# A GNN kernel on one core: where GpSimd waits for the rows it gathers

**Profile.** One profiled execution on the slowest core, in us unless ns is written; L12 is line 12 of the kernel. 1 busy time (PEld: TensorE's weight loads), 2 busy tenths in 40 slices (PEclk: granted clock), 3 DMA queues, 4 the chain that ended last, 5 costly groups with the idle time before them and its releaser, 6 DMA issues. The chain is left out here.

```text
span 6654.1 us, 60476 instructions
## 1 busy us (share of the span) xinstructions
PE 3255.9 (49%) x14685; PEld 2293.0 (34%) x14685; DVE 2193.3 (33%) x5075; ACT 1125.8 (17%) x2416; POOL 3207.3 (48%) x3406
## 2 busy tenths in 40 slices
PE   5444477747773445543353335633334256234353
PEld 3333355534452233332332322223334222233343
DVE  3112222322223223411121114423348544233485
ACT  0000122222222111100010002300114323001053
POOL 4664566446643665366546652066630420666302
PEclk7666676767776667665575557766667677666676
DMA  2111333323332332211131127944434489444343
GB/s 60 47 46 34 79 101 100 93 66 100 102 99 73 94 93 69 106 45 46 42 126 47 46 60 308 408 118 126 128 103 117 137 322 394 117 127 129 99 130 104
DMA packets 600928, 772.14 MB, mean 116 GB/s; under 512 B 89734, under 2 KB 507000, under 8 KB 588064
## 3 DMA queue, kind: packets, MB, share of 16 engines
q1 hardware_dynamic: 480000, 492.16, 22.0%
q0 software_dynamic: 120608, 276.12, 15.6%
HBM read 416.10 MB, written 351.82 MB: 115 GB/s over the span
## 5 line engine op out<-in xcount | busy, mean ns | idle before, releaser
L449 POOL DMA_INDIRECT arena<-table,idx_s x3128 | 2986.5, 955 | 2487.2 <-issue 887.8
L717 PE MATMUL ps<-arena,work 128*128 x4160 | 940.1, 363 | 906.9 <-issue 853.4
L717 PEld LDWEIGHTS ps<-arena,work 128*128 128x128 f32 x4160 | 786.5, 261 | 1163.7 <-issue 1162.0
L431 DVE TENSOR_SCALAR work<-iota_row,dl_s,w_s 128x128 f32<-128x128 f32 x1248 | 347.3, 356 | 446.5 <-remote 330.9
L1897 PE MATMUL ps<-ident,onehot 128*128 128x128 f32 x832 | 193.6, 377 | 614.1 <-DVE onehot L427 385.6
L1857 DVE TENSOR_TENSOR arena<-arena,ps 128x128 f32<-128x128 f32 x832 | 183.8, 282 | 822.1 <-remote 623.2
L427 DVE TENSOR_TENSOR work<-ps,dl_s 128x512 f32<-128x512 f32 x208 | 137.4, 688 | 948.2 <-remote 652.7
L888 DVE SCALAR_TENSOR_TENSOR arena<-ps,vecs,arena 128x256 f32<-128x256 f32 x208 | 100.6, 484 | 965.3 <-ACT arena L867 497.1
L1908 PE MATMUL ps<-arena 128*128 x1664 | 331.4, 363 | 168.3 <-issue 108.7
L1908 PEld LDWEIGHTS ps<-arena 128*128 128x128 f32 x1664 | 298.2, 269 | 201.4 <-issue 198.9
L1897 PEld LDWEIGHTS ps<-ident,onehot 128*128 128x128 f32 x832 | 135.2, 194 | 645.8 <-DVE onehot L427 402.3
(11 more groups left out here) (329 smaller groups left out, 4077.5 us busy)
## 6 DMA issues: line engine op xcount, KB each, us to landing
table<-arena SPq DMA_DIRECT2D x96, 2048.0 KB
values<-arena SPq DMA_DIRECT2D x832, 64.0 KB
arena<-values SPq DMA_DIRECT2D x208, 256.0 KB
arena<-table,idx_s POOLq DMA_INDIRECT x3128
arena<-edge_times SPq DMA_DIRECT2D x208, 128.0 KB
edge_part<-arena SPq DMA_DIRECT2D x208, 128.0 KB
table<-arena SPq DMA_DIRECT2D x50, 512.0 KB
arena<-edge_part SPq DMA_DIRECT2D x98, 256.0 KB
```

The lines of the kernel that those rows point to most:

```text
L431: is_dst = dve.tensor_scalar(home[:, at + c, :], iota, dl_s[:, ds(j + c, 1)], weight[:, ds(j + c, 1)], ALU.is_equal, ALU.mult)
L449: pool.indirect_dma_start(ring[:, ds(t % RING * 2 * H, width)], None, tab, bass.IndirectOffsetOnAxis(ap=idx_s[:, t:t + 1], axis=0)).then_i ...
L717: mm = pe.matmul(accf[:, ds(b, P)], o, ring[:, ds(slot, H)], start=False, stop=False, skip_group_check=True)
```

**Old kernel.**

- median of 3 runs: 6669.53 us (6668.03 to 6680.55)
- profiled execution, own time: 6655.79 us
- its span: 6654.1 us
- GpSimd busy: 3207.3 us, of it 2986.5 us in 3128 gathers
- TensorE busy: 3255.9 us
- mean granted TensorE clock: 0.673

**Reference program.**

```python
# first network, three layers: weighted mean over incoming edges
msg = e_w[:, None] * h[src]
agg = jax.ops.segment_sum(msg, dst, num_segments=N)
# second: an MLP on node and edge features, summed over incoming edges
combined = jnp.concatenate([x[row], ef], axis=1)
msg = jax.nn.relu(combined @ Wn1 + bn1) @ Wn2 + bn2
# third, two layers: one matrix for each of 8 relations
msg = xt[src, etypes]
# fourth, two layers: attention scores over 8 heads, a matrix for each of 32 edge types
kw = kT[src, :, etype]
m = vT[src, :, etype]
a = jnp.einsum('ehd,ehd->eh', kw, q[dst]) * pri[:, etype].T / SQRT_D
```

**Modification.**

`gathers` gets a number `rest`. A quad whose number (counted from one) divides by `rest` is now handed over right behind its own four gathers, so that GpSimd issues nothing until they have landed; the other quads are still handed over one quad later. `rest` is 4 in general and 2 in the edge and score passes.

```diff
-        def gathers(pool, tab, width, freed, joins=None):
+        def gathers(pool, tab, width, freed, joins=None, rest=4):
+
+            handed = [0]
...
-                if t % 4 == 3 and t >= 7:
-                    hand_over(t // 4 - 1)
-            for k in range((EDGE_TILES - 4) // 4, TILE_QUADS):
+                if t % 4 == 3:
+                    done = t // 4 + 1
+                    for k in range(handed[0], done if done % rest == 0 else done - 1):
+                        hand_over(k)
+                        handed[0] = k + 1
+            for k in range(handed[0], TILE_QUADS):
                 hand_over(k)
...
-                    gathers(pool, tab, H, freed)
+                    gathers(pool, tab, H, freed, rest=2 if edges else 4)
...
-                    gathers(pool, table, H, freed, joins)
+                    gathers(pool, table, H, freed, joins, rest=4)
...
-                        gathers(pool, table32, 2 * H, freed)
+                        gathers(pool, table32, 2 * H, freed, rest=2)
```

**Predicted.** The prediction took the consumers to bound the passes. Pauses of 526 us, less 714 us of old waits and 173 us of tails, gave -361 us; it chose a gain of 200 us, so 6470 us, range 6370 to 6590 us.

**After the run.** The kernel now needs 2.4% less time.

| | before | after |
|---|---|---|
| median | 6668.78 us (4 runs) | 6509.19 us (6506.1 to 6513.11, 4 runs) |
| span of the profiled execution | 6654.1 us | 6510.3 us |
| GpSimd busy in gathers | 2986.5 us | 2991.6 us |
| mean granted TensorE clock | 0.673 | 0.665 |

The ratio after to before is 0.9758, 95% interval 0.9743 to 0.9772: 160 us less in the medians, 144 us in the profiled spans.

A forecast was written before the change was run, and what follows sets the result against it.

The forecast's parts named there:

- The passes are held by the consumers, whose matmuls wait for no semaphore while gathers are issued without a break: All eight passes: GpSimd waits 714 us, mostly for the ring; a matmul waits about 1 us for nothing the profile shows.
- The pauses cost 1.8 to 2.5 us each, 526 to 730 us in all: GpSimd's gather stream: 292 pauses add 526 us at 1.8 us each, or 730 us with a 2.5 us landing under load.
- The sum: Whole kernel: 526 us of pauses less 714 us of old waits less 173 us of tails, -361 us.
- The old waits of 714 us go: First to last gather of eight passes: GpSimd's waits, 714 us over 8 x 488, vanish if the engines are fed.
- The tails shrink from 237 us by 173 us: TensorE's work behind the last gathers: 237 us in total shrinks to some 64 us.
- Most of the gain lies in the four plain passes: The four passes with few pauses, 24 each: they bring most of the likeliest gain of 200 us.
- Instructions reach the engines only when the gather queue runs empty: Instruction supply during gathers: a reading the trace doesn't prove; one pause feeds some seven quads.
- The forecast of 200 us less: Whole kernel: the likeliest gain, 200 us, as some ring waits stay, above all in edge passes.
- 157 us: Whole kernel: the gain if a landing of 2.5 us under load makes the pauses cost 730 us.

**Why the prediction was right in direction and range, and where it missed.**

The main cause of the measured 2.4% is that regular gaps in GpSimd's stream of gathers let TensorE and the other consumers keep up, so that little work is left behind the last gather of a pass. Over the eight passes the stretches from first to last gather became longer, 4614 to 4663 us, but the time behind the last gather fell by 203 us, from 306 to 103 us. A kernel with the pauses alone, which tells the others of landed rows as late as before, had a ratio of 0.9738 (0.9712 to 0.9763) against the change's 0.9758 (0.9743 to 0.9772), so the earlier hand-over has no share that can be measured.

The passes are called by their work: four plain ones, two edge passes in which TensorE also computes an MLP, and two score passes with rows twice as wide. The prediction's steps:

- *The passes are held by the consumers, whose matmuls wait for no semaphore while gathers are issued without a break.* Right in part. In the second network's pass GpSimd did wait for TensorE's work: in all of its 16 waits for a ring slot it went on 0.27 us behind the matmul that freed the slot. In the other three plain passes the slot had been free for long: in 46 of 48 waits, 180.8 of 220.1 us, the matmuls in question had ended 19.0 to 35.9 us before GpSimd went on, and in 47 of the 48 a raise of TensorE's counter is recorded less than 0.3 us ahead of that. So word of TensorE's work came late. The same holds for the start of the second pass, where TensorE did 10 matmuls in 50 us before and 134 after: ScalarE started 28.8 us behind the matmuls that it waits for, and VectorE and TensorE waited in turn for it. That stall was a chain of semaphore waits, and the step has it as slow issue. Single matmuls that wait for no semaphore are there beside it, in the plain passes.
- *The pauses cost 1.8 to 2.5 us each, 526 to 730 us in all.* There are 288 pauses and not 292 (48 in each of the edge and score passes), and at their places the distance of two gathers was 668 us over the usual 1.25 us in all, 2.3 us each: 2.1 us at the median in plain and edge passes, 2.5 us on average in the score passes (121.2 and 122.9 us in 48 each). The sum used 526 us, which was 142 us too little. The wait behind a gather was 2.18 us on average where the profile names the landing, 0.30 us of it normal issue. The Trainium skill, "DMA: Bandwidth & Descriptors", section "Anatomy of one DMA — SWDGE (gpsimd) path", puts a fixed cost of about 2 us on such a DMA, most of it the receipt of the last write; the trace agrees with its 2.18 us.
- *The old waits of 714 us go.* 619 us went. The stretches from first to last gather are 763 us over 8 x 487.5 us after the change, 668 us of it at the pauses and 95 us elsewhere. With the dearer pauses that made 49 us more, where the sum had 188 us less. In the first pass only 5 waits, 9.8 us, lie outside the places of the pauses.
- *The tails shrink from 237 us by 173 us.* The start times of the table give 219 us for the old tails, and 232 us with the second pass put right. Measured from the last gather to the end of the work, the tails shrank by 203 us: 133 us in the six narrow passes (210 to 77 us) and 70 us in the score passes (96 to 26 us), for which the table, up to TensorE's last row, has a tail of 37 us. The rest of that tail the prediction didn't count. There the softmax of the first score pass began 22.21 us after VectorE's last row, behind late stores of gathered values, and 5.31 us after it with the change.
- *Most of the gain lies in the four plain passes.* Wrong: they gave 49 us of 154 us, the edge passes 58 us and the score passes 47 us. The step took fewer pauses for a net gain, and looked at their cost and not at what they serve. With the counts swapped (48 pauses in plain passes, 24 in edge and score passes) the kernel took 1.0131 times the time of the one before: in edge passes, at 663 us each, 24 pauses were paid and the ring waits stayed.
- *Instructions reach the engines only when the gather queue runs empty.* The runs don't bear this out, and don't quite refute it. Four dependent memsets in place of each wait made a gap of 2.8 us, and with it TensorE ran in full groups through most of the first pass; as length and kind of the gap changed together, it isn't shown which of them did it. With half of the bytes in each gather nothing got better (16 matmuls in place of 10 in 50 us of the second pass's start, and the same stall of 28.8 us). And the packets of the instruction queues show no hold-up in their own length: in the kernel before those of 16 KB took 1.00 us at the median in the passes (1.94 us at most) and 0.97 us outside (1.77 us at most); how long a packet waited for its start isn't in the trace. One of them lay between 190 and 210 us (queue: packets, MB, share),

```profile
q0 software_dynamic: 480, 0.98, 18.6%
q8 instruction: 1, 0.02, 0.3%
```

  and TensorE stayed as slow behind it as ahead of it (window, length, then busy us and count of PE, PEld, DVE, ACT, POOL, then PE clock, DMA share, GB/s):

```profile
195.00:200.00 5.00, 0.79 (x3) 0.86 (x3) 0.00 (x0) 0.00 (x0) 3.78 (x4) 0.50 0.20 52
...
205.00:210.00 5.00, 1.26 (x3) 0.86 (x3) 0.05 (x1) 0.00 (x0) 2.84 (x3) 0.50 0.20 52
```

  The Trainium skill has a rule on this in the same page, section "Queues, rings and completion order": each DMA engine takes turns between its queue rows packet by packet, so an instruction packet would wait behind no more than a packet of the gathers. By it an unbroken stream of gathers would not starve the instruction queue; the length of the packets in this trace, 1.00 us beside 0.97 us, agrees as far as it goes.

The forecast of 200 us less was near the measured 160 us, and that was in part luck. The sum itself gave 361 us less, 200 us was chosen between it and 157 us, and the misses of the terms had different signs: the pauses and the waits that stayed took back 237 us (142 + 95), and the tails gave 30 us more than the 173 us.

What stays open is why word of TensorE's work comes late, and why it issues slowly, under an unbroken stream of gathers. The bytes of the gathers are ruled out as far as halving them shows; the number of their packets and GpSimd's own issuing are not, and neither was varied alone.

Where the gaps count differs by pass. With gaps only while the ring first fills the ratio was 0.9928, with gaps only after that 0.9835, and the two add up to the whole. An edge pass took about 631 us with head gaps alone and 644 us with later gaps alone. The head gaps took away a wait of 24 to 27 us for the first reuse of the ring; they didn't keep TensorE close behind GpSimd, as 51 to 56 us were left behind the last gather with them alone, as without any, and 10.5 us with both. A score pass took 668 us with head gaps alone and 621 us with later gaps alone.

**What to carry to other kernels.**

When the consumers of a long stream of gathers show idle time under "issue" that goes away in the tail, or go on long after the instruction that they wait for has ended, try a short gap in the stream, and judge it by the time behind the last gather as much as by the producer's own. The number and length of gaps have to be found for each kind of pass: too few are paid for and cure nothing (24 in an edge pass), and too many lengthen a pass (48 in a plain one, 12 to 20 us more than with 24). Gaps in the first fill of a ring took away the long wait at its end here, 24 to 27 us in an edge pass, and gaps were needed behind it too for a short tail. Before you call a producer's wait for a ring slot a slow consumer, compare its end with the end of the instruction that frees the slot: 46 of 48 such waits in three plain passes here ended 19 us or more behind it.

**What the runs showed of the hardware.**

- With a gather each 1.25 us and no break, TensorE can fall to single matmuls with 1.0 to 2.4 us of idle time before each, at a granted clock of 0.50, that is 1.2 GHz, with no semaphore to wait for; behind a break of 3.76 us it ran eight in 1.05 us.
- In such a stream an engine can go on long after the matmul that it waits for: ScalarE 28.8 us behind it at the start of both edge passes (0.04 us at the median), GpSimd 19.0 to 27.2 us behind it in the first pass (0.27 us where it waited for TensorE's work itself).
- A break of 2.8 us made of memsets in place of a wait of 2.1 us for landed rows shortened each plain pass by 13 to 19 us although GpSimd spent more time in breaks.
- A gather of 64 rows took GpSimd 1.21 us from start to start in place of 1.25 us for 128 rows: half of the rows save 3%.
- The kernel before took 6669 us on one chip and 6730 us on two others, 0.9% apart; the ratios of the change and of its pauses alone agreed across them.
